# Sparsemax attention: another order at the head of an item, and candidates stored rank by rank

### What does this kernel compute?

```python
def sparsemax(x):
    x = x - jnp.max(x, axis=-1, keepdims=True)
    zs = -jnp.sort(-x, axis=-1)
    rho = jnp.arange(1, L + 1, dtype=x.dtype)
    cssv = jnp.cumsum(zs, axis=-1) - 1.0
    support = zs > cssv / rho
    k = jnp.maximum(jnp.sum(support, axis=-1, keepdims=True), 1)
    tau = jnp.take_along_axis(cssv, k - 1, axis=-1) / k.astype(x.dtype)
    return jnp.clip(x - tau, 0.0)
...
scores = jnp.einsum('bhqd,bhkd->bhqk', qh, kh) * scale
attn = sparsemax(scores)
out = jnp.einsum('bhqk,bhkd->bhqd', attn, vh)
```

### Which lines change?

Four edits in the attention program. The candidates of a tile are stored as 8 ranks of 38 instead of 38 stretches of 8, so the eight results of a MAX8 are written 38 elements apart, and all readers of one or several ranks read without gaps. TensorE issues the last product of item i-4 ahead of the first scores of item i instead of behind them. ScalarE copies that item's output between the second score piece and the first Relu piece, instead of behind both Relu pieces. On VectorE, `slope` comes five places (ten MAX8) later in the fourth tile.

```diff
@@ -417,7 +417,7 @@
         scores = sb("scores", [P, SLOTS, TILES, KEYS])
         attn = sb("attn", [P, NT, 2 * BANK])
         o_sb = sb("o", [P, 2, QUERIES])
-        cand = sb("cand", [P, SLOTS, TILES, CHUNKS, 8])
+        cand = sb("cand", [P, SLOTS, TILES, 8, CHUNKS])
         junk, junk2 = sb("junk", [P, KEYS]), sb("junk2", [P, KEYS])
         junk_act = sb("junk_act", [P, TILES, CAND])
         junk_act0 = sb("junk_act0", [P, TILES, CHUNKS * SECOND])
@@ -561,6 +561,11 @@
                     pe.wait_ge(loaded[u], 16 * LOADS * (g + 1))
                 order = groups(do_s, do_t)
                 turn_at = ("s", 1) if do_s else ("t", 0)
+                if has(i, LAG + 1):
+
+                    last = NT - 1
+                    p = next(p for o in groups(has(i, 1), has(i, LAG + 1)) for kd, n, p in o if (kd, n) == ("t", last))
+                    multiply(i - LAG - 1, last, (ut - 1) % U, before_prev(i) + p)
                 for part, own in enumerate(order):
                     for kind, n, place in own:
                         if (kind, n) == turn_at and do_t:
@@ -585,12 +590,7 @@
                                                       q_st[0:SCORE_ROWS + TAU_ROWS, ut], start=True, stop=True)
                         mm.then_inc(piece_made, 1)
 
-                    if part == 0:
-                        if has(i, LAG + 1):
-                            last = NT - 1
-                            p = next(p for o in groups(has(i, 1), has(i, LAG + 1)) for kd, n, p in o if (kd, n) == ("t", last))
-                            multiply(i - LAG - 1, last, (ut - 1) % U, before_prev(i) + p)
-                    else:
+                    if part > 0:
                         for kd, n, p in order[part - 1]:
                             if kd == "t":
                                 multiply(i - LAG, n, ut, before(i) + p)
@@ -616,9 +616,18 @@
                     act.wait_ge(tau_tried, (ROUNDS - 1) * i + r)
                 for t in range(TILES):
                     w, into = (SECOND, junk_act0) if r == 0 else (8, junk_act)
-                    ins = nc.scalar.activation(into[:, t].rearrange("p (a b) -> p a b", a=CHUNKS), cand[:, u % SLOTS, t, :, 0:w], ACT.Relu,
+                    ins = nc.scalar.activation(into[:, t].rearrange("p (a b) -> p a b", b=CHUNKS), cand[:, u % SLOTS, t, 0:w], ACT.Relu,
                                                bias=ntau[:, u % 2, t:t + 1], accum_out=excess[:, u % 2, r, t:t + 1])
                 ins.then_inc(excess_made, 1)
+
+            def copy_out(i, u):
+
+                o_slot = (u - LAG - 1) % 2
+                act.wait_ge(products, NT * (i - LAG))
+                if not isinstance(i, int) or i > LAG + 2:
+
+                    act.wait_ge(out_stored[o_slot], 32 * (i - LAG - 1 - o_slot))
+                nc.scalar.copy(o_sb[:, o_slot], out_ps[:]).then_inc(out_copied, 1)
 
             def step(i, u):
                 do_s, do_t = has(i, 0), has(i, LAG)
@@ -634,6 +643,8 @@
                         if (kind, n) == turn_at and do_t:
                             act.wait_ge(tau_turned, i - LAG + 1)
                             nc.scalar.copy(q_st[SCORE_ROWS:SCORE_ROWS + TAU_ROWS, ut], turn_ps[SCORE_ROWS:SCORE_ROWS + TAU_ROWS]).then_inc(tau_in_q, 1)
+                        if (kind, n) == ("t", 0) and has(i, LAG + 1):
+                            copy_out(i, u)
                         if kind == "t" and (not isinstance(i, int) or i > LAG):
 
                             act.wait_ge(products, NT * (i - LAG - 1) + n + 1)
@@ -645,14 +656,8 @@
                             rows = P if T_PIECES[n][-1] < KCHUNKS - 1 else LAST_KEYS
                             w = len(T_PIECES[n]) * BANK
                             nc.scalar.activation(attn[0:rows, n, 0:w], at[0:rows, 0:w], ACT.Relu).then_inc(piece_used, 1)
-                    if g == 0 and has(i, LAG + 1):
-                        o_slot = (u - LAG - 1) % 2
-                        act.wait_ge(products, NT * (i - LAG))
-                        if not isinstance(i, int) or i > LAG + 2:
-
-                            act.wait_ge(out_stored[o_slot], 32 * (i - LAG - 1 - o_slot))
-                        nc.scalar.copy(o_sb[:, o_slot], out_ps[:]).then_inc(out_copied, 1)
-
+                    if g == 0 and not do_t and has(i, LAG + 1):
+                        copy_out(i, u)
                     if g == 0 and has(i, 2):
                         measure_excess(i - 2, (u - 2) % U, ROUNDS - 1)
                     if g > 0 and has(i, 1):
@@ -684,7 +689,7 @@
             def view(tile, values, width, n):
 
                 flat = tile[:, n * width:(n + 1) * width]
-                return flat.rearrange("p (a b) -> p a b", a=CHUNKS) if len(values.shape) == 3 else flat
+                return flat.rearrange("p (a b) -> p a b", b=CHUNKS) if len(values.shape) == 3 else flat
 
             def zeros_like(values):
                 return (zeros[:].unsqueeze(2) if len(values.shape) == 3 else zeros[:]).broadcast_to(list(values.shape))
@@ -709,12 +714,12 @@
 
                     dve.wait_ge(tau_split, i - 1)
                     dve.sem_inc(passed, 1)
-                V.tensor_reduce(tops[:, u % 2].rearrange("p r t -> p t r"), c[:, :, :, 0:8:7].rearrange("p t c r -> p t r c"), AX.X, ALU.max, negate=True)
-                yield from link(V.tensor_reduce(w1[:], c[:, :, :, 0], AX.X, ALU.add))
+                V.tensor_reduce(tops[:, u % 2].rearrange("p r t -> p t r"), c[:, :, 0:8:7], AX.X, ALU.max, negate=True)
+                yield from link(V.tensor_reduce(w1[:], c[:, :, 0], AX.X, ALU.add))
                 yield from link(V.tensor_scalar(nt, w1[:], -1.0 / CHUNKS, None, ALU.mult))
                 for t in range(TILES):
-                    measure_own(t, c[:, t, :, 0:FIRST], CHUNKS * FIRST, nt)
-                    ins = measure_count(t, c[:, t, :, 0:FIRST], CHUNKS * FIRST, nt, count[:, t:t + 1])
+                    measure_own(t, c[:, t, 0:FIRST], CHUNKS * FIRST, nt)
+                    ins = measure_count(t, c[:, t, 0:FIRST], CHUNKS * FIRST, nt, count[:, t:t + 1])
                 yield from link(ins)
                 e = own_excess[:]
                 V.scalar_tensor_tensor(out=w2[:], in0=e, scalar=1.0, in1=e, op0=ALU.subtract, op1=ALU.mult)
@@ -726,7 +731,7 @@
                 yield
                 dve.wait_ge(guessed, i + 1)
                 for t in range(TILES):
-                    ins = measure_count(t, c[:, t, :, 0:SECOND], CHUNKS * SECOND, nt, count4[:, t:t + 1])
+                    ins = measure_count(t, c[:, t, 0:SECOND], CHUNKS * SECOND, nt, count4[:, t:t + 1])
                 yield from link(ins)
                 yield from link(V.tensor_scalar(count4[:], count4[:], 1.0, None, ALU.max))
                 V.reciprocal(per_count[:, u % 2], count4[:]).then_inc(counted, 1)
@@ -837,6 +842,8 @@
                     if t == 2 and has(i, 2):
                         yield from settle(i - 2, last, link)
                     if t == 3 and has(i, 1):
+                        for _ in range(5):
+                            yield
                         yield from slope(i - 1, prev, link)
 
                     dve.sem_inc(passed, 1)
@@ -848,7 +855,7 @@
                         dve.wait_ge(piece_used, before(i) + score_place(2 * t + 1, has(i, LAG)) + 1)
                         dve.sem_inc(passed, 1)
                         for c, (lo, hi) in enumerate(RUNS):
-                            ins = V.max(cand[:, u % SLOTS, t, c], scores[:, u % SLOTS, t, lo:hi])
+                            ins = V.max(cand[:, u % SLOTS, t, :, c], scores[:, u % SLOTS, t, lo:hi])
                             if c % 2:
                                 next(side, None)
                         if t == TILES - 1:
```

### What does the profiler show before the change?

How to read it: one execution, slowest core, us unless ns; L and a number is a source line. 1 busy time by engine, 2 the same in 40 slices (tenths; PEclk the granted TensorE clock), 3 DMA queues, 4 the chain that set the end, 5 groups by cost and what they waited for, 6 DMA issues and landing times. The chain is left out here.

```text
span 7720.4 us, 167239 instructions
## 1 busy us (share of the span) xinstructions
PE 5764.2 (75%) x20864; PEld 1911.7 (25%) x20864; DVE 6286.3 (81%) x51708; ACT 5867.6 (76%) x13220; POOL 2216.7 (29%) x10037
## 2 busy tenths in 40 slices
PE   8966777776776776767767777677777776899999
PEld 5531111111111111111111111111111111566666
DVE  5559999999999999999999999999999997444443
ACT  3329889998998998988989999899999997222222
POOL 2213333333333333333333333333333333000000
PEclk9986666666666666666666666666666766899999
DMA  6651111111111111111111111111111111111110
GB/s 210 219 177 23 30 29 28 30 30 28 29 32 29 29 31 27 30 26 29 31 28 30 30 29 32 27 29 29 32 28 31 29 31 37 63 46 49 40 44 22
DMA packets 315602, 344.11 MB, mean 45 GB/s; under 512 B 113912, under 2 KB 238464, under 8 KB 314240
## 3 DMA queue, kind: packets, MB, share of 16 engines
q1 hardware_dynamic: 311936, 324.40, 15.4%
q0 software_dynamic: 2304, 8.39, 0.3%
HBM read 212.38 MB, written 120.10 MB: 43 GB/s over the span
## 5 line engine op out<-in xcount | busy, mean ns | idle before, releaser
L851 DVE MAX8 a_cand<-a_scores 128x8 f32<-128x42 f32 (+1 forms) x38912 | 4367.2, 186 | 213.6 <-issue 210.5
L619 ACT ACTIVATE a_junk_act<-a_cand,a_ntau 128x304 f32<-128x304 f32 (+1 forms) x4096 | 2065.9, 517 | 102.6 <-DVE a_ntau L725 51.3
L584 PE MATMUL a_ring<-a_q,a_k 99*128 99x512 bf16 (+1 forms) x3328 | 1487.4, 560 | 743.4 <-ACT a_scores L643 438.1
L647 ACT ACTIVATE a_attn<-a_ring 128x1024 f32<-128x1024 f32 (+1 forms) x1792 | 1648.9, 969 | 128.8 <-PE a_ring L584 126.4
L643 ACT COPY a_scores<-a_ring 128x1024 f32<-128x1024 f32 (+1 forms) x2048 | 1605.5, 825 | 143.7 <-DVEq L817 74.5
L580 PE MATMUL a_ring<-a_k,a_q 96*128 96x512 bf16 (+1 forms) x4096 | 1324.3, 453 | 404.2 <-ACT a_scores L643 371.0
L534 PE MATMUL a_out<-a_attn,a_v 128*16 128x512 f32 (+1 forms) x6656 | 1545.9, 795 | 1.7 <-ACT a_attn L647 1.7
L580 PEld LDWEIGHTS a_ring<-a_k,a_q 96*128 96x128 bf16 x4096 | 361.3, 115 | 2031.5 <-ACT a_attn L647 980.0
L619 ACT ACTIVATION_READ_ACCUMULATOR a_junk_act<-a_cand,a_ntau 128x1 f32 x4096 | 823.1, 201 | 0.0
L584 PEld LDWEIGHTS a_ring<-a_q,a_k 99*128 99x128 bf16 (+1 forms) x3328 | 306.1, 123 | 1590.2 <-ACT a_scores L643 1215.6
L1187 ACT ACTIVATE e_hid<-e_hid_ps,e_b_in 128x512 f32<-128x512 f32 x256 | 172.9, 686 | 669.8 <-PE e_hid_ps L1134 669.4
(11 more groups left out here) (172 smaller groups left out, 5911.8 us busy)
## 6 DMA issues: line engine op xcount, KB each, us to landing
a_k<-k_parts SPq DMA_DIRECT2D x1536, 50.0 KB
k_parts<-p_ks SPq DMA_DIRECT2D x48, 800.5 KB, 7.4
o_parts<-a_o SPq DMA_DIRECT2D x1024, 32.0 KB, 1.6
e_o<-o_parts SPq DMA_DIRECT2D x64, 512.0 KB, 6.5
p_ctx<-in_ctx_t SPq DMA_DIRECT2D x16, 1601.0 KB, 8.5
v_heads<-p_v SPq DMA_DIRECT2D x16, 1536.0 KB
a_q<-q_parts SPq DMA_DIRECT2D x1536, 16.0 KB
a_v<-v_heads SPq DMA_DIRECT2D x256, 96.0 KB
```

The source lines that it names most:

```text
L584: mm = nc.tensor.matmul(at[0:rows, m * BANK:(m + 1) * BANK], k_st[0:SCORE_ROWS + TAU_ROWS, ut, c * P:c * P + rows], q_st[0:SCORE_ROWS + TA ...
L619: ins = nc.scalar.activation(into[:, t].rearrange("p (a b) -> p a b", a=CHUNKS), cand[:, u % SLOTS, t, :, 0:w], ACT.Relu, bias=ntau[:, u % ...
L647: nc.scalar.activation(attn[0:rows, n, 0:w], at[0:rows, 0:w], ACT.Relu).then_inc(piece_used, 1)
L851: ins = V.max(cand[:, u % SLOTS, t, c], scores[:, u % SLOTS, t, lo:hi])
```

### How fast was the old version?

| | |
|---|---|
| time, median of 3 runs | 7719.2 us (7714.17 to 7721.12) |
| the profiled execution: time, span | 7722.33 us, 7720.4 us |
| busy over the span: PE, DVE, ACT, POOL | 5764.2, 6286.3, 5867.6, 2216.7 us |
| 3000 to 4000 us (in the attention program): PE, DVE, ACT, POOL busy | 694.61, 917.47, 888.84, 339.85 us |
| items begun in that stretch (by L712, once per item) | 42 |
| granted TensorE clock in that stretch | 0.65 |

### What was expected?

The prediction took VectorE to bound the attention program: 0.4 us (reductions) plus 0.5 us (slope) per item, about 230 us over 256 items, cut to 190 us for ScalarE, gave 7530 us, range 7430 to 7740 us.

### What happened to the run time?

Run time went down by 3.0%.

The kernel takes 7487.34 us (7480.28 to 7489.48, 4 runs) against 7718.6 us before: ratio 0.9699, 95% interval 0.9683 to 0.9716, so 231 us less. The profiled execution has a span of 7487.6 us. Granted TensorE clock between 3000 and 4000 us: 0.67, against 0.65 before.

The account below looks back on a forecast made before the run.

Parts of the forecast that it names:

- VectorE bounds the attention program: Attention program, 3000 to 4000 us: VectorE, busy 917 us against ScalarE's 889, was claimed to set the 23.8 us per item.
- The shorter reductions, 0.4 us per item: VectorE, two reductions of `start`: reading without gaps was to save about 0.9 ns x 456 elements, 0.4 us per item.
- The later slope covers the wait, 0.5 us per item: VectorE, `slope`: about 1.1 us of delay was to cover most waits for GpSimd, giving 0.5 us per item.
- The early product and copy only let ScalarE follow: Item head: up to 0.7 us per item less ScalarE waiting, keeping it just under VectorE's new 22.9 us.
- The spread write of MAX8 costs nothing: VectorE, MAX8: write hidden behind the next MAX8's 42 reads, held likelier than 1.1 us per item if paid.
- The sum: Whole kernel: 0.9 us per item saved on VectorE, about 230 us over 256 items, lowered to 190 us.
- ScalarE as the limit of part of the items: Attention program: ScalarE was to become the limit in some items, so 40 us came off the gain, leaving 190 us.

### Why was the prediction right in size and wrong in cause?

**The main cause of the 231 us is ScalarE's idle time at the head of an item; ending it gave 152 us.** In items without a general search ScalarE worked without a break but for two waits on TensorE, for example 0.53 us ahead of the first Relu and 0.73 us ahead of the output copy. From one output copy to the next it took 22.5 us, as a median of the items under 24 us. With the new order at the head alone this median is 21.9 us, and the kernel takes 7567.1 us, 152 us less than the 7718.7 us of before. The shorter reductions and the later slope, made without that order, give 60 us together (7658.7 us) and leave the median at 22.5 us. On top of the new order they give the remaining 80 us, 44 and 36.

**"VectorE bounds the attention program": wrong for the items without a search, and the step that failed.** It was argued from 917 busy us of 1000 against ScalarE's 889, and from the fact that no idle time of VectorE was put down to a score copy. But its wait for GpSimd's fall (how much the excess fell from one round to the next, which `slope` needs) was there, 25.6 us, and GpSimd made the fall from ScalarE's third sum. So it was a wait for ScalarE, through a third engine. The trace of before shows it in one quiet item: GpSimd waits 0.93 us for ScalarE's sum ahead of the fall (3100.10 us), and VectorE 1.19 us for the fall. The busy shares could not decide it, for VectorE's include the general searches (34 looks at 1601 scores in 5000 us). Around these ScalarE waited for VectorE, 70.7 us in those 5000 us; in between VectorE waited for ScalarE. The Trainium skill, "Perfetto Trace Analysis", Identifying the Most-Contended Engine, takes the engine with the highest occupancy as the one to optimize first. Here that engine was VectorE, and the measurement decides otherwise. The same page, Optimization Strategy, has one look for the gaps of an engine and for the instruction that ends them. Done for ScalarE in this trace, that leads to the larger part of the gain: 40 gaps of up to 0.8 us ahead of the output copy in 42 items.

**The shorter reductions, 0.4 us per item: right as a duration, wrong as a gain.** They measured 0.34 us (699 to 472 ns and 415 to 301 ns). Alone they changed the time by 7 us, within the uncertainty, and VectorE's wait for the fall rose from 25.6 to 35.3 us in 1000 us. With the order at the head changed first, they were worth 44 us of the 87 that 0.34 us per item would make.

**The later slope covers the wait, 0.5 us per item: wrong.** That would be 128 us; alone it gave 47 us, and with the shorter reductions beside it VectorE still waited 25.3 us in 1000 us. The distance of two output copies in quiet items did not change with it (22.5 us before and with the later slope alone). What it gave came around the items with a search, where ScalarE waited 33 us less for VectorE in 5000 us; why is open. In the whole change the wait is 3.5 us, and with the new order alone it was already 4.6 us.

**The early product and copy only let ScalarE follow: wrong.** Their 0.7 us per item was named as what keeps ScalarE under VectorE's new time and counted nothing in the sum. They were the largest gain: the product first, alone, 88 us; with the copy ahead of the Relu, 152 us. The second idle spot, 0.53 us ahead of the Relu, was not counted.

**The spread write of MAX8 costs nothing: right, though why was not measured.** 56 MAX8 in a row take 5.89 us after and 5.88 us before. With the candidates rank by rank and nothing else changed, VectorE's busy time per item fell by 0.33 us, and the reductions alone account for 0.34 us.

**The sum.** 190 us were forecast and 231 us came, and that the two are near is in good part luck. The forecast had nothing from ScalarE's side and 230 us from VectorE's, less 40; what came was 152 us from ScalarE's side and 80 from VectorE's. One thing ties the two together. VectorE's wait for the fall, 0.6 us per item, which the forecast gave to the later slope, is the room that VectorE leaves when ScalarE becomes faster. ScalarE lost some 1.2 us per item in its two gaps, over 300 us in 256 items, but with the gaps closed the quiet item became only 0.6 us shorter. By then VectorE hardly waited (4.6 us in 1000), and ScalarE waited for VectorE's first guess instead, 104.7 us in 5000 against 28.6. It fits that the shorter reductions paid only behind the new order.

**ScalarE as the limit of part of the items: borne out for the kernel after.** The 40 us taken off for it were meant for that; no run shows their size. In the kernel after there are quiet items in which ScalarE stands nowhere still, 20.97 us from one output copy to the next (3149.56 to 3170.53 us). In others it waits: 47.2 us for VectorE's first guess and 59.4 us for TensorE's score pieces in 5000 us. So neither engine is the limit alone. ScalarE's work per item is 21.1 us before and after; its idle time went from 2.1 to 1.3 us per item.

### What carries over to other kernels?

When two engines are both some 90% busy, compare their time from item to item in a stretch without special events, not their shares over all. Here the engine with the lower share, whose few gaps came back in every item, set the pace there. Take many items, not one: two output copies of the kernel with the new order alone lay 21.09 us apart, 0.8 us less than its median. Follow a wait through the engine that ended it; an engine that made the value at once is only the messenger. Before savings are added up, ask what each would be worth alone: the same shorter reductions gave 7 us before the gap was closed and 44 us behind it.

### What did the runs show of the hardware?

- A TENSOR_REDUCE of VectorE that reads single float32 values 32 bytes apart took 1.87 ns for each further element, and 1.1 ns when they lie side by side (304 and 152 elements: 699 and 415 ns, against 472 and 301 ns). Where an instruction of the same engine (SCALAR_TENSOR_TENSOR) read such a layout in fours or pairs of values, it gained nothing from the gaps' going: 366 and 367 ns for 152 elements in fours, 292 and 294 ns for 76 in pairs.
- Eight results written 152 bytes apart didn't slow a row of MAX8: 56 of them took 5.88 us before and 5.89 us after, 105 ns each. The duration that the profile shows for one is no measure of its cost: it went from 186 to 198 ns in the kernel with the new order alone, with the old layout, and 56 in a row took 5.88 to 5.90 us there too.
